# One more wait on the queue that loads the adjacency: it starts when the masked layers' weights have landed

### Which function is being tuned?

```python
h = relu(layernorm(x));  x = x + L0(h, adj, W, a)       # masked softmax
h = relu(layernorm(x));  x = x + L1(h, adj, W, a, ...)  # 8 heads, mask after the softmax
h = relu(layernorm(x));  x = x + L2(h, adj, W, a)       # masked softmax, elu
h = relu(layernorm(x));  x = x + L3(h, adj, W, a)       # masked softmax

def masked(h, adj, W, a):                               # L0, L2 (W transposed), L3
    Wh = h @ W
    e = leaky_relu((Wh @ a_src)[:, None] + (Wh @ a_dst)[None, :], 0.2)
    e = where(adj > 0, e, very_negative)
    return softmax(e) @ Wh
```

### What does the change do?

SyncE waits for one more semaphore before it issues the loads of the adjacency. `w_loaded` is raised by 16 by each of the three loads of ScalarE's queue. Nothing else is changed; batch 1 of x and the heads' weights come behind the adjacency in the same queue.

```diff
             sp.dma_start(x[:, 0], x_h[0].rearrange("(t p) d -> p t d", p=P)).then_inc(x_in[0], 16)
 
             sp.wait_ge(x_in[0], 16)
+            sp.wait_ge(w_loaded, 48)
             for jt in range(T):
                 sp.dma_start(adj_rows[:, jt, :], adj_t_h[jt * P:(jt + 1) * P, :]).then_inc(adj_in[jt], 16)
                 if jt == 1:
```

### What does the profiler show before the change?

One profiled execution on the slowest core, in us unless ns is written; L12 is line 12 of the kernel. 1 busy time (PEld: TensorE's weight loads), 2 busy tenths in 40 slices (PEclk: granted clock), 3 DMA queues, 4 the chain that ended last, 5 costly groups with the idle time before them and its releaser, 6 DMA issues. The chain is left out here.

```text
span 525.4 us, 11558 instructions; the slowest of 8 cores (521.2 to 525.4 us)
## 1 busy us (share of the span) xinstructions
PE 470.5 (90%) x4958; PEld 459.2 (87%) x4958; DVE 404.4 (77%) x782; ACT 270.8 (52%) x330; POOL 69.1 (13%) x63
## 2 busy tenths in 40 slices
PE   0569977999999999999999999999999998874896
PEld 0459976899998999999999999999999998773796
DVE  3077679978998998487796789897696682878894
ACT  1252517376763755477567567666666512352200
POOL 6010641001020000000000010000001401343430
PEclk9969979899999999999999999999999998897799
DMA  5920000000000000000000000000000000000011
GB/s 140 295 77 1 1 1 0 2 2 1 1 1 2 1 1 2 1 1 4 1 1 1 1 3 1 1 1 2 1 2 2 1 1 0 1 2 0 1 41 41
DMA packets 6659, 8.49 MB, mean 16 GB/s; under 512 B 720, under 2 KB 5328, under 8 KB 6608
## 3 DMA queue, kind: packets, MB, share of 16 engines
q1 hardware_dynamic: 5920, 7.35, 4.7%
q10 hardware_dynamic: 688, 0.40, 0.4%
HBM read 6.70 MB, written 1.05 MB: 15 GB/s over the span
## 5 line engine op out<-in xcount | busy, mean ns | idle before, releaser
L1160 PE MATMUL ps<-v,tiles 128*128 128x128 f32 (+1 forms) x2816 | 349.5, 282 | 19.2 <-DVE tiles L530 10.0
L1160 PEld LDWEIGHTS ps<-v,tiles 128*128 128x128 f32 x2816 | 337.5, 197 | 24.2 <-issue 13.5
L530 DVE SCALAR_TENSOR_TENSOR tiles<-r_row,batch_cols,mask_gt 128x1024 f32<-128x1024 f32 x128 | 158.4, 1280 | 13.0 <-PE ps L1160 6.7
L968 ACT ACTIVATE sign<-r_row,batch_cols 128x1024 bf16<-128x1024 f32 x128 | 137.6, 1137 | 0.8 <-DVE weight_part L703 0.8
L300 POOL TENSOR_TENSOR rstd<-var_eps,minus_half 128x8 f32<-128x8 f32 x8 | 17.4, 2172 | 245.4 <-DVE var_eps L451 245.2
L530 DVE SCALAR_TENSOR_TENSOR tiles<-r_row,q,mask_gt 128x1024 f32<-128x1024 f32 x32 | 41.9, 1343 | 3.5 <-ACT r_row L883 3.5
L976 ACT ACTIVATE work_t<-ps 128x1024 f32<-128x1024 f32 x15 | 15.4, 1025 | 47.7 <-PE ps L1263 47.7
L608 DVE SCALAR_TENSOR_TENSOR work<-ps,scale,off 128x128 f32<-128x128 f32 x128 | 34.7, 344 | 4.9 <-PE ps L1160 4.1
L846 ACT ACTIVATE h_t<-ps 128x512 f32<-128x512 f32 x16 | 9.5, 595 | 52.6 <-PE ps L1090 52.4
L983 ACT ACTIVATE z<-ps 128x1024 f32<-128x1024 f32 x15 | 15.4, 1025 | 37.3 <-issue 32.8
L1274 PE MATMUL ps<-w_heads,work_t 128*128 128x128 f32 x256 | 31.4, 276 | 0.3 <-ACT work_t L992 0.3
(11 more groups left out here) (128 smaller groups left out, 383.6 us busy)
## 6 DMA issues: line engine op xcount, KB each, us to landing
tiles<-adj_t_in SPq DMA_DIRECT2D x8, 512.0 KB, 15.2
x_all<-x_in SPq DMA_DIRECT2D x2, 512.0 KB, 9.1
out<-x_all SPq DMA_DIRECT2D x4, 256.0 KB, 2.3
off<-w_out_in SPq DMA_DIRECT2D x1, 512.0 KB, 17.0
w_heads<-w_in_in SPq DMA_DIRECT2D x1, 512.0 KB, 12.2
off<-w_out_in ACTq DMA_DIRECT2D x1, 192.0 KB, 6.2
w_wide<-w_in_in ACTq DMA_DIRECT2D x1, 192.0 KB, 8.3
a_cols<-a_in ACTq DMA_DIRECT2D x1, 11.0 KB, 11.6
```

The source lines that it names most:

```text
L530: nc.vector.scalar_tensor_tensor(tiles[:, k, :], r_row[:, m % 2, :], q_j, mask[:, k, :], ALU.max, ALU.mult).then_inc(tile_ready, 1)
L968: nc.scalar.activation(sign[:, k, :], r_row[:, m % 2, :], ACT.Sign, bias=batch_cols[:, b, MINUS_Q, k, hd:hd + 1]).then_inc(sign_ready, 1)
L1160: last = nc.tensor.matmul(acc(m, it, 0, width), tiles[:, k, it * P:(it + 1) * P], v[:, m % 2, k, 0:width], start=new_bank, stop=(k == T - ...
```

### How fast was the old version?

| what | value |
|---|---|
| median of 3 runs (lowest, highest) | 527.0 us (526.33, 528.16) |
| the profiled execution: its time, its span on the slowest core | 527.2 us, 525.4 us |
| spans of the 8 cores | 521.2 to 525.4 us |
| busy share of the span: TensorE matmul, VectorE, ScalarE, GpSimd | 90%, 77%, 52%, 13% |
| ScalarE begins the signs of adjacency blocks 0, 1, 2, 3, 4 at | 12.10, 22.42, 25.96, 27.91, 30.61 us |
| VectorE makes h of batch 0 | from 10.37 us, 2.14 us busy |

### What was predicted before the run?

The prediction took the landing of the small weights, sharing DMA engines with the adjacency, to bound the kernel where the change acts. The copy of turned h, 3.8 us sooner, gave 527.0 - 3.8 = 523.2 us, between 520.8 and 525.6.

### Did it help?

Change in run time: -0.48%.

With the new wait the kernel took 524.8 us (523.55 to 525.17, 5 runs) against 527.0 us before: ratio 0.9952, 95% interval 0.9936 to 0.9969. In a second set of runs it took 523.75 us (523.01 to 524.38) against 526.51: ratio 0.9942 (0.9929 to 0.9955). So it gains 2.2 to 2.8 us. All times are of executions in which both dies ran alike; two in which the cores of one die took longer at a lower granted clock are left out (560.67 us with batch 1 of x behind block 2, 569.61 us of the kernel before).

A forecast was written before the change was run, and what follows sets the result against it.

The forecast's parts named there:

- The main cause: At the kernel's start: small weights, slowed by the adjacency on shared DMA engines, would land at about 11 us, 7.5 us sooner.
- the later blocks: Adjacency blocks 2, 3 and 4 would land at about 21.5, 23 and 25 us, just ahead of their signs on ScalarE.
- The start of the chain: From weights to copy of turned h: first adjacency block at about 16.2 us, copy at about 17.2, 3.8 us sooner.
- the pace of TensorE: In the first tens of us, a different granted clock could take or give under a us; not in the sum.
- The way to a slower kernel: At the start: weights slow even alone, landing at 18.5 us, copy at 24.9, about 531 us; slower given 0.04.
- nothing behind the first tile changes: After the first tile, moved from 32.0 to about 28.3 us, nothing waits for a load; its shift reaches the end.

### Why was the prediction right in direction and range, and too hopeful in size?

The kernel was expected at 523.2 us, 3.8 us faster. It was 524.8 us in the first runs and 523.75 in the second: 2.2 and 2.8 us faster. The main cause of the gain is that the small weights, loaded ahead of the adjacency and not beside it, land at 10.3 instead of 16.7 us on average over the cores, and the first tile of map 0 starts 1.8 us sooner on average and 2.0 us sooner on the slowest core. Of the 6.4 us, 3.0 are lost up to the copy of turned h, which now waits for the first adjacency block, 0.6 to the later blocks and about 1 to TensorE's pace.

**The main cause held.** The start of the kernel is set by when the masked layers' weights land, and these are held up by the adjacency on the same DMA engines. Four kernels place it on a scale. With the weights landing at 18.55 us at the latest the kernel took 527.0 us. With batch 1 of x moved from behind adjacency block 1 to behind block 4 and no new wait they landed at 21.79 us, and it took 530.5 us. With the weights issued at the start, without waiting for batch 0 of x, and the adjacency not held back, they landed at 8.56 us, and it took 521.3 us. With the change they land at 11.20 us at the latest, and the span of the slowest core falls by 2.0 us together with its first tile (32.03 to 30.06 us).

**The start of the chain was read well.** Weights were expected at about 11 us and landed at 10.88 on the slowest core. The first adjacency block was expected at 16.2 us and was there at 15.41; the copy of turned h was expected at 17.2 us and started at 16.37, right behind the sign of that block, so that block bounded it, as foreseen. Slowest core against slowest core, 4.6 us were won up to here, more than the 3.8 forecast.

**The step that failed was the later blocks.** The prediction gave 1.7 us to every 512 KB of the big queue, by the mean over all its packets, and had block 2 land at 21.5 us, just ahead of its sign. With 3 x 512 KB from the landing of block 0 to that of block 2 (block 1, batch 1 of x, block 2), block 2 landed 9.0 us behind block 0, not 5.3: at 24.41 us. ScalarE, which makes that sign ahead of the exponents, waited 1.97 us. Two things make it late. One is batch 1 of x: the same size of x, alone on the engines at the start, moved at about 172 GB/s, 3 us, while rows of 4 KB move at 287 GB/s and more once it is through. The other shows in what moved on that core from 15.41 to 24.41 us:

```profile
DMA packets 1523, 2.29 MB, mean 254 GB/s; under 512 B 68, under 2 KB 1092, under 8 KB 1523
```

That is 431 rows of 4 KB (1523 less 1092), while blocks 1 and 2 have 256. So a block isn't moved whole before the next one starts: rows of the blocks behind were moved ahead of the last rows of block 2, and 2.29 MB passed, not 1.57, at 254 GB/s, not the 308 that 1.7 us for 512 KB stands for. With the new wait and batch 1 of x behind block 4, no core waited for block 2 or a later one ahead of the first tile. But the price is smaller than that wait: by the medians the landings of blocks 2 and 3 cost 0.5 to 1 us of the kernel's time (523.75 us with the change, 523.2 with batch 1 of x behind block 2, 522.83 with it behind block 4), an estimate, since the intervals overlap.

**A term was mis-sized: the pace of TensorE.** The prediction allowed "under a us" either way for the clock, and left it out of the sum. These are the values, the products for the mean, the last copy of the values and the exponents on the slowest core before:

```profile
21.81 3.23 PE L1108 MATMUL ps<-w_wide,h_t 128*128 128x130 f32 x16
...
24.87 0.61 PE L1113 MATMUL ps<-w_wide,h_sum 128*128 128x128 f32 x4
25.52 0.39 ACT L860 ACTIVATE v_raw<-ps 128x260 f32<-128x260 f32 x1
...
27.32 0.30 ACT L873 ACTIVATE r_col<-top,bias_down 128x8 f32<-128x8 f32 x1 [0.31 <-DVE rise L492]
```

With the change the values take 3.80 us instead of 3.23, and the products for the mean 1.06 instead of 0.61: 1.0 us on the slowest cores. The records of the clock say why. On the slowest core before, they begin at 24.29 us, at full clock, in the midst of the values. With the change they begin at 22.29 us, again at full clock, but the values are over by then (17.19 to 20.99 us). So the copy of turned h came 4.6 us sooner and the full clock only 2.0. Why it comes no sooner is in part argued. With the change TensorE turns h from 12.18 to 14.13 us and then stands idle for 3.1 us, since the copy waits for the late adjacency, where before it ran straight on. The idle time alone doesn't set the pace: before, four cores took 3.8 us too without any. Over all cores the values took 3.4 us before and 3.8 us after. That work in the idle time raises the clock sooner is shown: with the new wait, batch 1 of x behind block 4 and 12 products added there, whose result nobody uses, the records begin at 14.6 to 17.8 us, ahead of the values on every core. The values then took 1.95 us on every core, and the kernel 521.95 us instead of 522.83 without the 12 products.

The sum on the slowest cores closes: 4.6 us won up to the copy, 1.0 lost to the pace, 1.7 more lost between the values' last copy and the exponents (3.49 us against 1.80), where the wait for block 2 stands. That leaves 1.9 to 2.0 us, and the first tile moved by 1.97.

**One core stood for eight.** The sum was made on the core that was slowest before, where the weights came latest (18.55 us; the mean of the cores was 16.7). In the profile after, that same core starts its first tile 5.2 us sooner, and another core 0.8 us later than before (28.45 to 29.22 us). The metric is the slowest of 8, and another core took over. Averaged over the cores, the copy of turned h comes only 3.4 us sooner (19.1 to 15.7 us), not 4.6; 0.5 us are lost in the values and the mean, 0.6 between the values' last copy and the exponents, and 0.5 between the exponents and the first tile (4.05 to 4.57 us), where TensorE's pace counts too: on core 1 the matmuls of the row took 421 ns each in the median, against 278 before. So the mean first tile moved by 1.8 us.

The way to a slower kernel that the prediction named, weights that take long even alone, is refuted by the 3.5 us from issue to landing. That nothing behind the first tile changes held on the slowest core: the rest of the span is 493.4 us before and 493.3 after. Averaged over the cores it is 494.2 and 493.1, so in these two executions 1.1 us of the other cores' gain stands behind the first tile; over half of it is on cores 1 and 6 (494.5 to 491.2 and 493.4 to 491.9 us), where the full clock, once recorded (from 32.64 and 31.15 us), stays for over 30 us, while on the other six it first falls to half for 10 us. That the time came as near to the forecast as it did is in part luck: on the slowest cores the copy of turned h came 0.8 us sooner than forecast, which covered a part of the 2.7 us lost behind it.

### What carries over to other kernels?

When small loads that everything waits for share the engines with a large stream, issue them first; issuing them at the very start (521.3 us) beat holding the stream back for them (524.8 and 523.75 us). When a stream is delayed, follow every one of its blocks to the instruction that is in line for it, with the rate of each kind of load and not the mean of the queue, and with the rows of later blocks that move before it is complete: here block 0 was foreseen and blocks 2 and 3 were not. Where the metric is the slowest core, work out the sum for all cores, since the core that gains most soon isn't the slowest any more.

### What did the runs show of the hardware that was not expected?

**What stands in one queue decides how long another waits.** With one 512 KB load moved back in the big queue (batch 1 of x, in pieces of 512 bytes, behind adjacency block 4 and not 1; no new wait), the last weight load took 14.6 us from issue to landing instead of 11.6 on the slowest core, and alone it took 3.5. While the weights moved, nearly the same number of pieces of the big queue passed, 1385 and 1351, but 2.03 and 2.85 MB.

**Two neighbouring cores got uneven rates where one of them started sooner.** The stretch 12 to 20 us of cores 2 and 3 (busy time of PE, PEld, DVE, ACT and POOL, granted clock, DMA share, GB/s in the last column), before:

```profile
12.00:20.00 8.00, 4.32 (x19) 3.95 (x20) 0.96 (x4) 1.74 (x5) 0.00 (x0) 1.00 0.93 286
...
12.00:20.00 8.00, 2.88 (x14) 2.85 (x14) 0.96 (x4) 1.50 (x2) 0.00 (x0) 1.00 0.94 273
```

and with the change:

```profile
12.00:20.00 8.00, 6.18 (x29) 5.18 (x27) 2.17 (x10) 5.47 (x10) 0.00 (x0) 1.00 1.01 354
...
12.00:20.00 8.00, 4.64 (x20) 3.97 (x21) 2.39 (x9) 3.15 (x6) 0.00 (x0) 1.00 0.72 188
```

The sum is nearly the same, 559 and 542 GB/s, but core 2, whose weights landed at 8.55 us, has nearly twice the rate of core 3, whose weights landed at 11.09. Part of core 3's lower figure is its own later start. On cores 6 and 7 it is 252 and 259 before, and 312 and 209 after. On cores 4 and 5, whose adjacency was issued nearly together (11.04 and 11.23 us), it stays even: 270 and 282 before, 238 and 236 after. The Trainium skill, page "HBM Reference", section "Specifications (TRN2)", says that the two cores of a domain share its bandwidth. Uneven parts at nearly the same sum fit it, but no run here shows that this is the limit.

**TensorE's pace ahead of the first record of its clock.** Two stretches of core 7 with the change, the values and the first products of map 0 (columns as above):

```profile
17.00:21.00 4.00, 3.81 (x18) 3.84 (x18) 0.43 (x1) 2.50 (x5) 0.00 (x0) 1.00 0.94 256
31.20:35.30 4.10, 3.86 (x24) 3.83 (x24) 4.03 (x21) 1.50 (x2) 1.45 (x1) 0.50 0.29 105
```

In the second the granted clock is 0.50, 1.2 of 2.4 GHz, and 8 products (16 matmuls) take 3.78 us, against 1.95 us from 40.70 us on, where it is 1.00. In the first the view prints 1.00, and 8 products take 3.80 us all the same. But that 1.00 is no reading: the trace of this core holds no record of the clock before 22.29 us, and the view prints 1.00 where there is none. The durations tell the pace there, and it is that of the low level. The same holds for the other kernels: the first record begins between 20.01 and 24.29 us on the cores before, and where it falls into the values, their time is shortened (3.23 us on the slowest core before, 3.80 or 3.81 on four cores). The Trainium skill, page "TensorE: Matmul & The Clock Gate", section "Part 1: The HAM clock gate (the "warmup" mystery)", says that the default is the low clock and that activity lifts it. The durations agree, 3.80 us ahead of the first record and 1.95 us where the added products brought it ahead of the values.
